# A gated cross-attention and ternary FFN block on one core: G evicted by whole heads, and the first weight sums moved into V

## What was changed

- G of a head now goes to one of three pairs of banks (B01, B23, B67), and ScalarE and VectorE take the whole head (1024 columns) in one instruction each, where two of 512 did it.
- V's first product waits for the low part of G's last head (which lies in B01), where it waited for the one before the last.
- ScalarE's passes over Wo come after two of three heads. Wo's first two heads are transposed in three portions (two blocks, one, one) where it was two portions (three blocks, one).
- All eight gate units are loaded into V's space and summed during V: four on ScalarE, four in halves on VectorE. V's pair 4 may be written only when all twelve sums are done. Attention has two tiles of sums fewer (8 in place of 10).
- The high parts of the first two tiles of x are copied by GpSimd, not by ScalarE.
- The first load of w_kc_kv is issued from ScalarE's queue.

```diff
--- before.py
+++ after.py
@@ -56,7 +56,7 @@
 GATE, VAL, OUT = range(NM)
 MATS = (GATE, OUT, VAL)
 TURNED = (0, 1, 2, 3, 9, 10, 11, 12, 13, 14)
-NS = 2 + 2 * TB
+NS = 2 * TB
 NG = 4
 RECYCLED = {10: 2, 11: 2, 12: 8, 13: 8, 14: 10, 15: 10}
 
@@ -106,7 +106,7 @@
         parts = raf[:, 6144:8192].bitcast(F16).rearrange("p (s k n) -> p s k n", s=2, k=2)
         unit_s = raf[:, 4096:6144].rearrange("p (s n) -> p s n", s=2)
         unit_p = raf[:, 6144:8192].rearrange("p (s n) -> p s n", s=2)
-        first_units = [vaf[:, 9216 + 2048 * u:10240 + 2048 * u] for u in range(NG)]
+        first_units = [vaf[:, 1024 + 2048 * u:2048 + 2048 * u] for u in (4, 5, 6, 7, 0, 1, 2, 3)]
         ternary = raf[:, 8704:9728].bitcast(BF16).rearrange("p (s n) -> p s n", s=2)
         xn = raf[:, 10752:11264]
         x_parts = raf[:, 8192:8704].bitcast(F16).rearrange("p (k n) -> p k n", k=2)
@@ -156,7 +156,7 @@
         smax = sb("smax", [P, 2, H], F32)
         ssum = sb("ssum", [P, 2, H], F32)
         rsum = sb("rsum", [P, 2, H], F32)
-        wsum = sb("wsum", [P, NM, NU + NG // 2], F32)
+        wsum = sb("wsum", [P, NM, 3 * NG], F32)
         gam = sb("gam", [P, 4, NM], F32)
         am = sb("am", [P, 2, 4], F32)
         unscale = sb("unscale", [P, 2, 2], F32)
@@ -171,8 +171,8 @@
         B01 = pb("B01", [P, 2, 512])
         B23 = pb("B23", [P, 2, 512])
         B4B5 = pb("B45", [P, 2, 512])
-        B6 = pb("B6", [P, 512])
-        B7 = pb("B7", [P, 512])
+        B67 = pb("B67", [P, 2, 512])
+        B6, B7 = B67[:, 0, :], B67[:, 1, :]
         B45 = B4, B5 = B4B5[:, 0, :], B4B5[:, 1, :]
 
 
@@ -212,7 +212,7 @@
         a_pv, a_x1 = sem("a_pv"), sem("a_x1")
 
         u_sum, u_gsum, u_gam = sem("u_sum"), sem("u_gsum"), sem("u_gam")
-        l_gs, s_gs = [sem(f"l_gs{u}") for u in range(NG)], sem("s_gs")
+        l_gs, s_gs = [sem(f"l_gs{u}") for u in range(NU)], sem("s_gs")
         l_xn = sem("l_xn")
         u_clip, u_round, u_tern = sem("u_clip"), sem("u_round"), sem("u_tern")
         l_t = [sem(f"l_t{i}") for i in range(2)]
@@ -260,11 +260,15 @@
 
         def sum_source(t):
 
-            return (GATE, t + 2) if t < 2 else (MATS[(t - 2) // TB + 1], (t - 2) % TB)
+            return MATS[t // TB + 1], t % TB
 
         def sum_columns(m):
 
-            return NU + NG // 2 if m == GATE else NU
+            return 3 * NG if m == GATE else NU
+
+        def g_banks(h):
+
+            return (B01, B23, B67)[h % 3]
 
         def v_bank(j, f):
 
@@ -290,8 +294,8 @@
             load_cq(0)
             for i in range(NL):
                 h = slice(2 * FIRST[i], 2 * FIRST[i + 1])
-                sp.dma_start(wckv_sb[:, h, :], Wckv[h].rearrange("h k d -> k h d")).then_inc(l_wckv[i], 16)
                 if i:
+                    sp.dma_start(wckv_sb[:, h, :], Wckv[h].rearrange("h k d -> k h d")).then_inc(l_wckv[i], 16)
                     sp.dma_start(wkr_sb[:, h, :], Wkr[h].rearrange("h d r -> d h r")).then_inc(l_wkr[i], 16)
                 if i != 1:
                     load_cq(i or 1)
@@ -307,7 +311,9 @@
                 sp.dma_start(x_first[t], x_t[0][:, t]).then_inc(l_xf[t], 16)
             sp.wait_ge(cq_done, H)
             sp.wait_ge(s_kvT, 1)
-            for u in range(NG):
+            for u in range(NU):
+                if u >= NG:
+                    sp.wait_ge(g_done, 4 * (u - NG + 1))
                 sp.dma_start(first_units[u].rearrange("p (a d) -> p a d", a=2), gw_u[u]).then_inc(l_gs[u], 16)
             def load_x(b):
 
@@ -493,6 +499,11 @@
 
             rstd(0, 0)
             rstd(1, 1)
+            for t in range(2):
+                pool.wait_ge(a_xn, t + 1)
+                if t:
+                    pool.wait_ge(l_xn, 16)
+                pool.tensor_copy(early_parts[:, 0, :], xn).then_inc(a_xTh, 1)
             for t in range(NT):
                 if t == TB * (B - 1):
                     pool.wait_ge(u_gam, NM)
@@ -535,6 +546,7 @@
             act.dma_start(kv_sb, ctx_v).then_inc(l_kv, 16)
             h = slice(0, 2 * FIRST[1])
             act.dma_start(cos_sb, cos_t[0:P]).then_inc(l_cos, 16)
+            act.dma_start(wckv_sb[:, h, :], Wckv[h].rearrange("h k d -> k h d")).then_inc(l_wckv[0], 16)
             act.dma_start(wkr_sb[:, h, :], Wkr[h].rearrange("h d r -> d h r")).then_inc(l_wkr[0], 16)
 
             def cq_copy(j):
@@ -574,22 +586,20 @@
 
             act.wait_ge(s_scl, 1)
             act.wait_ge(t_done, H)
-            for n in range(2 * H):
-                h, q = n // 2, n % 2
-                act.wait_ge(g_done, n + 1)
-                src = (B01, B23)[h % 2][:, q, :]
-                act.activation(GA[:, 0, 2 * q:2 * q + 2, :, h * L:h * L + L].rearrange("p m b l -> p (m b) l"),
-                               src.rearrange("p (k l) -> p k l", l=L), ACT.Copy, scale=scl[:, 0:1]).then_inc(g_high, 1)
-                if n % 3 == 2 and n < 26:
-                    k = n // 3
+            for h in range(H):
+                act.wait_ge(g_done, h + 1)
+                act.activation(GA[:, 0, :, :, h * L:h * L + L].rearrange("p m b l -> p (m b) l"),
+                               g_banks(h).rearrange("p q (k l) -> p (q k) l", l=L), ACT.Copy, scale=scl[:, 0:1]).then_inc(g_high, 1)
+                if h % 3 and h < 12:
+                    k = h - h // 3 - 1
                     if k % 2 == 0:
                         act.wait_ge(l_wo[k // 2], 16)
                     if k:
                         act.wait_ge(s_wo, k)
                     act.activation(absolute, wo_sb[:, k // 2, 1024 * (k % 2):1024 * (k % 2) + 1024], ACT.Abs,
                                    accum_out=mx_wo[:, k:k + 1]).then_inc(s_wo, 1)
-                if n in (9, 11):
-                    wo_copy(n // 2 - 4)
+                if h in (4, 5):
+                    wo_copy(h - 4)
             act.wait_ge(l_g, 32)
             act.activation(tg[:, :], tg[:, :], ACT.Tanh).then_inc(s_tg, 1)
 
@@ -604,17 +614,17 @@
             def v_high_part(j, f):
 
                 act.wait_ge(v_done, 2 * j + f + 1)
-                if j == NG and f == 1:
-                    act.wait_ge(s_gs, 3 * NG // 2)
+                if j == NG:
+                    act.wait_ge(s_gs, 3 * NG)
                 act.activation(VA[:, 2 * f:2 * f + 2, 0, j, :], v_bank(j, f)[:, :, :], ACT.Copy,
                                scale=scl[:, 1:2]).then_inc(v_high, 1)
 
             def x_part(t):
 
                 act.wait_ge(a_xn, t + 1)
-                if t == 1 or t > 3:
-                    act.wait_ge(l_xn, 16 * (t if t == 1 else t - 1))
-                act.activation((x_parts if t > 2 else early_parts)[:, 0, :], xn, ACT.Copy).then_inc(a_xTh, 1)
+                if t > 3:
+                    act.wait_ge(l_xn, 16 * (t - 1))
+                act.activation(x_parts[:, 0, :], xn, ACT.Copy).then_inc(a_xTh, 1)
 
             wo_copy(2)
             wo_copy(3)
@@ -624,12 +634,10 @@
                     wo_copy(2 * j + 4)
                     wo_copy(2 * j + 5)
                 v_high_part(j, 1)
-                if j in (0, 2):
-                    u = j // 2
+                if j < NG:
+                    u = (0, 1, 4, 5)[j]
                     act.wait_ge(l_gs[u], 16)
-                    act.activation(first_units[u], first_units[u], ACT.Abs, accum_out=wsum[:, GATE, u:u + 1]).then_inc(s_gs, 1)
-                if j in (1, 3):
-                    x_part(j // 2)
+                    act.activation(first_units[u], first_units[u], ACT.Abs, accum_out=wsum[:, GATE, j:j + 1]).then_inc(s_gs, 1)
 
             def prob_high(t, s):
 
@@ -649,7 +657,7 @@
             def unit_sum(t, i):
 
                 m, n = sum_source(t)
-                k = 2 * n + i + sum_columns(m) - NU
+                k = 2 * n + i
                 act.wait_ge(l_us[i], 16 * (t + 1))
                 act.activation(unit_s[:, i, :], unit_s[:, i, :], ACT.Abs, accum_out=wsum[:, m, k:k + 1]).then_inc(u_sum, 1)
 
@@ -901,17 +909,18 @@
                 pe.wait_ge(t_copied, 2 if h == 0 else H)
                 if h % 4 == 0:
                     pe.wait_ge(l_wq[h // 4], 16)
-                for mm_ in range(2):
-                    if h >= 2:
-                        pe.wait_ge(g_low, 2 * (h - 2) + mm_ + 1)
-                    for m in range(2):
-                        d0 = (2 * mm_ + m) * P
-                        mm = pe.matmul((B01, B23)[h % 2][:, mm_, m * BL:(m + 1) * BL], wq_sb[:, h, d0:d0 + P],
-                                       T_sb[:, h, :], start=True, stop=True)
-                    mm.then_inc(g_done, 1)
-                if h in (2, 4):
+                if h == 2:
+                    pe.wait_ge(kr_copied, NJ)
+                    pe.wait_ge(at_copied, NJ)
+                if h >= 3:
+                    pe.wait_ge(g_low, h - 2)
+                for m in range(DM):
+                    mm = pe.matmul(g_banks(h)[:, m // 2, m % 2 * BL:(m % 2 + 1) * BL], wq_sb[:, h, m * P:m * P + P],
+                                   T_sb[:, h, :], start=True, stop=True)
```

(36 more changed lines are left out.)

## The computation

```python
def attention(hidden_q, kv_c, Wq, w_kc_q, w_kc_kv, W_qr, W_kr, Wo):   # H=16 heads, K=128, D_CQ=384, R=64
    q_hk = (hidden_q @ Wq.T).reshape(b, s, H, K)
    q_big = einsum('bshk,hkq->bshq', q_hk, w_kc_q)
    kv_rope = kv_c * cos[None] + _rotate_half(kv_c) * sin[None]
    q_r = einsum('bshq,hqr->bhsr', q_big, W_qr)
    k_r = einsum('bld,hdr->bhlr', kv_rope, W_kr)
    attn = softmax(einsum('bhsr,bhlr->bhsl', q_r, k_r))
    ctx_c = einsum('bhsl,bld->bhsd', attn, kv_rope)
    ctx_lat = einsum('bhsd,hkd->bshk', ctx_c, w_kc_kv)
    return ctx_lat.reshape(b, s, H * K) @ Wo.T

def bit_linear(x, w, b):
    scale_x = 127.0 / clip(max(abs(x), axis=-1), 1e-05)
    x_dq = clip(round(x * scale_x), -128, 127) / scale_x
    gamma_w = clip(mean(abs(w)), 1e-05)
    w_dq = clip(round(w / gamma_w), -1, 1) * gamma_w
    return x_dq @ w_dq.T + b

# x: (4, 512, 512), ctx: (4, 64, 128), hidden width 2048
x = x + tanh(g_xattn[0]) * attention(layernorm(x), ctx, ...)
n = layernorm(x)
x = x + tanh(g_ffn[0]) * bit_linear(silu(bit_linear(n, gate_w, gate_b)) * bit_linear(n, val_w, val_b), out_w, out_b)
```

## Baseline

| | us |
|---|---|
| median of 3 runs | 468.7 (468.14 to 470.06) |
| profiled execution | 469.21 |
| its span in the profile | 467.4 |
| TensorE busy (PE) | 454.8, 97% |
| VectorE busy (DVE) | 390.4, 84% |
| ScalarE busy (ACT) | 296.4, 63% |
| GpSimd busy (POOL) | 127.5, 27% |

### Its profile

The page is one execution under the profiler, slowest core; times in us unless marked ns, Lnnn a source line. Parts: engine busy times, 40 slices in busy tenths (PEclk is TensorE's granted clock), DMA queues, the critical chain, the costliest instruction groups (busy, mean ns, idle before and its releaser), DMA issues.

```text
span 467.4 us, 7040 instructions
## 1 busy us (share of the span) xinstructions
PE 454.8 (97%) x2284; PEld 222.1 (48%) x2298; DVE 390.4 (84%) x725; ACT 296.4 (63%) x419; POOL 127.5 (27%) x199
## 2 busy tenths in 40 slices
PE   7998999999999999999999999999999999999996
PEld 6776784334444444544434444444444444444442
DVE  2378797768968999999898988999998988888784
ACT  3666997875666888886777546544554555555441
POOL 0000000003222222223233312435444444443510
PEclk9999999999999999999999999999999999999999
DMA  8999300258799999979999953353454443333434
GB/s 261 335 389 408 115 1 1 54 172 269 194 250 245 258 321 245 264 161 200 242 214 228 253 138 60 60 71 73 94 103 92 89 88 81 81 81 83 104 69 113
DMA packets 135166, 76.68 MB, mean 164 GB/s; under 512 B 110944, under 2 KB 117600, under 8 KB 134624
## 3 DMA queue, kind: packets, MB, share of 16 engines
q1 hardware_dynamic: 134448, 76.04, 64.4%
q10 hardware_dynamic: 688, 0.26, 0.2%
HBM read 45.61 MB, written 4.19 MB: 107 GB/s over the span
## 4 chain that ended last, share of the span: by engine, by line
PE 71%; DVE 12%; DMA 5%; ACT 4%; SPq 3%; issue 2%; POOL 1%; DVEq 0%; ACTq 0%; POOLq 0%
PE B L1059 18%; PE B L995 16%; PE B L965 12%; PE B L1084 8%; PE B L940 4%; PE B L909 2%; DVE VA L1413 2%; DVE hm L1419 2%; PE B L849 2%; ACT GA L581 2%; PE B L1051 2%; DMA RA<-RA 2%; DMA RA<-GA 1%; PE B L839 1%; SPq L358 1%
## 5 line engine op out<-in xcount | busy, mean ns | idle before, releaser
L1059 PE MATMUL B<-GA,RA 128*128 128x512 bf16 x512 | 116.2, 380 | 0.0
L995 PE MATMUL B<-VA,RA 128*128 128x512 f16 x384 | 85.5, 379 | 2.4 <-DMA RA<-GA 1.7
L965 PE MATMUL B<-GA,RA 128*128 128x512 f16 x384 | 86.1, 379 | 0.3 <-DVE RA L1333 0.3
L1059 PEld LDWEIGHTS B<-GA,RA 128*128 128x128 bf16 x512 | 47.5, 98 | 59.9 <-issue 7.0
L773 ACT ACTIVATE GA<-B,unscale 128x512 f32<-128x512 f32 x64 | 42.9, 685 | 28.6 <-PE B L1059 27.5
L995 PEld LDWEIGHTS B<-VA,RA 128*128 128x128 f16 x384 | 37.1, 98 | 47.8 <-issue 3.5
L965 PEld LDWEIGHTS B<-GA,RA 128*128 128x128 f16 x384 | 37.4, 98 | 46.4 <-issue 2.7
L473 POOL TENSOR_TENSOR RA<-RA,rsum 128x1024 f32<-128x1024 f32 x16 | 34.9, 2179 | 88.0 <-DVE rsum L1351 88.0
L1084 PE MATMUL B<-VA 128*128 128x512 bf16 x242 | 56.8, 379 | 1.2 <-DMA VA<-VA 0.5
L1413 DVE SCALAR_TENSOR_TENSOR VA<-B,unscale,GA 128x512 f32<-128x512 f32 x64 | 46.8, 747 | 11.6 <-PE B L1059 9.0
L1084 PEld LDWEIGHTS B<-VA 128*128 128x128 bf16 x256 | 25.0, 98 | 31.0 <-issue 1.0
(11 more groups left out here) (140 smaller groups left out, 669.9 us busy)
## 6 DMA issues: line engine op xcount, KB each, us to landing
RA<-L_ffn_out_w SPq DMA_DIRECT2D x16, 512.0 KB, 4.5
RA<-L_ffn_val_w SPq DMA_DIRECT2D x16, 512.0 KB, 4.8
RA<-L_ffn_gate_w SPq DMA_DIRECT2D x12, 512.0 KB, 4.1
VA<-L_xattn_Wq SPq DMA_DIRECT2D x4, 1024.0 KB, 11.5
XA<-L_xattn_Wo SPq DMA_DIRECT2D x4, 1024.0 KB, 14.2
XA<-x SPq DMA_DIRECT2D x4, 1024.0 KB, 8.0
out<-XA SPq DMA_DIRECT2D x16, 256.0 KB, 2.2
VA<-L_ffn_gate_w SPq DMA_DIRECT2D x4, 512.0 KB, 16.1
```

The source lines that it names most:

```text
L965: mm = pe.matmul(B01[:, half, :], xnT[:, s, xp, m, :], GA[:, gp, m, b, 512 * half:512 * half + 512], start=(n == 0), stop=(n == 3 * DM - 1))
L995: mm = pe.matmul(B45[s][:, :], probT[:, s, pp, j, :], VA[:, b, vp, j, :], start=(j == 0 and n == 0), stop=(j == NJ - 1 and n == 2))
L1059: mm = pe.matmul(bank, xqT[:, s, m, :], w[:, c // 2, 2 * (c % 2):2 * (c % 2) + 2, :, m, :], start=(first and m == 0), stop=(not first and ...
```

## Expected

The prediction took TensorE, busy for 97% of the span, to set the pace, so only its small idle times around G and V could change. Sum: 468.7 - 0.4 (G and V) - 0.7 (attention) = 467.6 us, range 465.2 to 470.3.

## On the chip

Change in run time: +0.52%.

The changed kernel takes 470.06 us (median of 20 executions, 468.51 to 472.9), the kernel before 468.09 us (20 executions beside them): a ratio of 1.0052, 95% interval 1.004 to 1.0065. It is slower by half a per cent: 2.0 us by the two medians, 2.4 us by the ratio, which is not their quotient (that is 1.0042). The profiled executions are nearer to each other (spans 467.4 and 468.3 us): the one of before, 469.21 us, lay above its median.

The account below looks back on a forecast made before the run.

Parts of the forecast that it names:

- G itself: G stage: whole-head evictions save 0.18 us per head, about 2 us over twelve; last head multiplied some 3 us earlier.
- The wait at V's door: G to V: V's first product needs the last head's bank, yet V was expected to begin 1.6 us earlier.
- the exposed wait: Before V's first product: eviction 1.1 us and low part 1.3 us stand exposed, less 0.9 us of transposes.
- the term of 1.6 us: Start of V: expected 1.6 us earlier, after G's faster end and the exposed wait for its last head.
- The sums in V: V stage: four more half sums of 0.6 us on busy VectorE; with the stalls, 0.4 us of gain left.
- two stalls of V: V stage: VectorE's work for the first two pairs, and ScalarE's pair 4 behind the last sum; about 1.2 us in all.
- counted 0.7 us: Attention: two tiles of sums and 2 MB of loads vanish; 0.7 us back of TensorE's 0.74 us idle around 135 us.
- The first load's other queue: Start of the kernel: issuing the first load from another queue was to change nothing.

## Review

### Why the prediction was wrong

The prediction was 467.6 us with a range of 465.2 to 470.3, a small gain at most; the changed kernel is slower by 0.52% (1.004 to 1.0065). The median of 470.06 us is just inside that range, but the direction was wrong.

**The main cause.** The change holds one gain and three costs, and the costs are larger. The new eviction of G (whole heads from three pairs of banks, with what stays beside it: the passes over Wo and the copies of x on GpSimd) made the kernel faster: with the other three parts undone it ran at 0.9961 of the kernel before (0.9944 to 0.9978), about 1.8 us. Against it stand three costs. G's last head lies in a pair of banks that V's first product needs: 0.40% (undone alone, the ratio went from 1.0052 to 1.0012). The gate sums in V: 0.26% (undone alone, 1.0026). The first load on ScalarE's queue: 0.24% (undone alone, 1.0028). -0.39 + 0.40 + 0.26 + 0.24 = +0.51%, and +0.52% was measured. Each of these shares is uncertain by 0.2 to 0.3%, so that the sum agrees so closely is partly luck, which of the three costs is the largest is not settled, and taken alone the shares of the sums and of the load are at the edge of the noise. Each has a second comparison behind it that does not use the changed kernel: the bank 0.42% (1.0028 with the load undone, 0.9986 with load and bank undone), the sums 0.25% (added to the kernel at 0.9961, it ran at 0.9986), the load 0.21% (added alone to the kernel before: 1.0021, 1.0002 to 1.004). With these three in their place the sum is +0.49%. By the figures the bank is the largest, and it alone cancels all that the new eviction wins.

**G itself: right kind, too large.** The prediction had whole-head evictions and a third pair end the last multiplication some 3 us earlier. From G's first product to the transposes behind its last one the profile shows 31.59 us before (39.23 to 70.82) and 29.48 after (40.61 to 70.09): 2.1 us. Back to back ScalarE now begins a head's eviction every 1.00 us, where two narrow ones took 1.14: 0.14 us saved per head, where the prediction had estimated 0.18. Behind 57.84 us TensorE now runs through G without a stop, and 0.5 us is all that it still waits for an eviction there, so a faster one had little more to give.

**The wait at V's door: seen, but under-priced.** The prediction saw that V's first product needs the bank of G's last head, put the exposed wait at 1.5 us, and had V begin 1.6 us earlier. TensorE stood 1.84 us there. ScalarE's eviction of that head ended at 71.4 us, but VectorE was then at the small steps of V's scale (70.88 to 71.72), begun only when head 14's low part was done, and so wrote the last low part from 71.64 to 72.9. Those steps on VectorE are not in the prediction's account. With a gain of 2.1 us, not 3, this left 0.20 us of G's 2.1. With the pairs of banks in another order, so that the last head lies in the third pair, the whole 2.11 us arrives: G's first product to V's first took 30.45 us against 32.56 before and 32.36 after. In the prediction's sum this is the term of 1.6 us, which was 0.2.

**The sums in V: right mechanism, under-priced.** The prediction expected two stalls of V, 1.2 us in all. V grew by 1.76 us in the profile; TensorE waited 2.2 us for V's low parts in three places, the longest, 1.65 us, behind ScalarE's eviction of pair 4, which stood 1.57 us for the last half sum. With the sums put back alone V took 30.59 us again.

**Attention: gives back more than predicted, and still not enough.** The prediction counted 0.7 us. The four profiles with all gate sums in V show attention at 173.3 to 174.3 us (mean 173.8), the four with ten tiles of sums in it at 174.9 to 176.8 (mean 175.8): 2.1 us, as TensorE waited 1.6 to 3.4 us for the probabilities' transposing DMAs in the latter and 0 to 1.1 in the former. Against that stand V's 1.85 us (mean of the same profiles) and 0.44 us at the very end, where the last store of the output landed 2.4 to 2.5 us after its issue in the former and 2.0 in the latter; why is open. By these means the move costs 0.2 us, by the times 1.2 us. Three of the four profiles with ten tiles of sums were of executions 1.1 to 1.9 us above their kernel's median. The fourth, of the kernel before with the load moved, lay at its median (468.91 us of 469.03) and shows attention at 174.9: counted with it alone, attention gives back 1.1 us, and the move costs 1.2. That fits the times, but it is one profile.

**The first load's other queue: predicted nothing, cost 1.1 us.** This step was wrong outright. The load of w_kc_kv, third in line on SyncE's queue, became the third on ScalarE's, issued at about the same moment (1.74 us against 1.64), and the first transposes of the keys wait for it. From SyncE's queue it landed 3.9 to 5.2 us after its issue and in time in every profile (four of four). From ScalarE's it took 4.8 to 7.1 us, and TensorE waited 1.4 us for it in the changed kernel, 2.2 us with the sums put back, 0.7 us in the kernel before with this one edit, and not at all with the banks in another order. Little of the delay was made good before G: G began at 38.85 to 42.04 us in these four, at 39.0 to 39.6 in the others. What moved up into the freed place on SyncE's queue is a load of w_kc_q of three times the size, now issued at 1.64 us and not at 2.14. The Trainium skill (DMA: Bandwidth & Descriptors, Queues, rings and completion order) states that each DMA engine goes round between the queues it has work for, a whole packet at a time; that would let a later load of the longer queue share the engines with this one. The trace of the changed kernel agrees: from 4.5 to 6.5 us 401 packets of SyncE's queue and 305 of ScalarE's ran side by side. Why the load is late by 2 us in one execution and in time in another is not shown.

A part of this cost comes from the clock. With the sums put back (and the load on ScalarE's queue) TensorE idled 2.24 us before 9 us, and the granted clock was then at 0.5, the lower of its two levels, until some point before 13 us. From the first key transposes to G's first product that profile took 33.3 us, the seven others 31.6 to 32.4. Of the 56 executions of the four kernels with the load on ScalarE's queue 9 have a mean granted clock of 0.996 or less; of the 36 of the three with it on SyncE's none has, nor have the 58 of the kernel before beside them. The Trainium skill (TensorE: Matmul & The Clock Gate, Part 1) states that the throttled state is the default and activity releases it; the traces agree, with the first transposes at the lower pace (417 to 421 ns each, 272 to 283 later) in every profile, the drop behind an idle stretch and the return behind work. The changed kernel's four such executions took 471.2 to 472.3 us, the median of its other sixteen is 469.93.

### What to carry to other kernels

When an added buffer takes turns with those of the next stage, work out which buffer the last piece falls into, and let it be one that the next stage does not want first: here a rotation by one place was worth 1.9 us, about as much as the new eviction itself. Before a reader of several sums is put on a full engine's path, look at who must wait for the last of them. At the start of a kernel a load on which TensorE waits is not moved to another queue for the sake of issue time alone: compare its landing with the first use over several executions.

### What the runs showed of the hardware

- The same 128 KB load landed 3.9 to 5.2 us after its issue from SyncE's queue in four profiles and 4.8 to 7.1 us after it from ScalarE's in four, issued 0.1 us later; TensorE waited 0 to 2.2 us for it in the latter and never in the former. Kernels with it on ScalarE's queue had a standard deviation of 1.2 to 1.4 us over their executions, the others 0.8 to 1.2.
- Behind an idle stretch of TensorE of 2.24 us, from 6.5 to 8.8 us, the granted clock was 0.5 from 9 us to some point before 13 us, where it had been 1.0; behind one of 1.4 us at nearly the same place, in another kernel, it stayed at 1.0. One profile shows each.
- Every one of the eight profiles starts with TensorE at its lower pace (most 128x128 transposes take 417 to 421 ns, and 272 to 283 ns from some point between 5 and 8 us on), though the rows of the granted clock say 1.00 there.
- The last store of the output landed 2.0 us after its issue in the four kernels with ten tiles of sums in attention and 2.4 to 2.5 us after it in the four with eight. The cause is open.
- A whole head's eviction of 1024 columns over two banks took 1.12 us on ScalarE and 1.28 us on VectorE, where two of 512 had taken 2 x 0.73 and 2 x 0.75 us. Back to back ScalarE began one every 1.00 us against two every 1.14.
